# A recommendation tower on one core: transposes behind later look-ups, the first look-up of the next unit between the gram steps, index conversions at other look-ups

## The chip, the cores and the metric

The kernel runs on one core of one Trainium2 chip. The metric is the device time of one execution in microseconds (us). Before the change the median of three runs is 389.03 us (387.62 to 390.66).

## The reference

For 2048 samples the reference fetches 26 embedding rows of 128 numbers each, one from each of 26 tables, by the sample's 26 indices. Together with a dense vector of 128 numbers that makes 27 vectors a sample. It forms all 351 dot products of two different vectors of a sample, puts the dense vector ahead of them and once more behind them, and sends the 607 numbers through a tower of three layers:

```
e = stack([tbl_0[ids[:, 0]], ..., tbl_25[ids[:, 25]]], axis=1)
combined = concatenate([dense[:, None, :], e], axis=1)          # 2048 x 27 x 128
inter = einsum('bfd,bgd->bfg', combined, combined)[:, iu, ju]   # 351 pairs, f < g
h = concatenate([dense, inter, dense], axis=1)                  # 2048 x 607
h = maximum(h @ W_top1 + b_top1, 0)                             # 512
h = maximum(h @ W_top2 + b_top2, 0)                             # 256
y = h @ W_top3                                                  # 1
```

## The kernel before

The samples are worked on in 8 units (u = 0 to 7) of 256, each of two tiles t of 128. The 16 larger tables are read by **gathers**: GpSimd issues one indirect DMA a table and tile (line 305), 256 in all, into `emb`. TensorE turns four gathered vectors at a time (a **transpose group**, `turn`, line 598), and ScalarE copies the result into `embT` (`turned`, line 450). The ten smallest tables lie in SBUF; their rows are fetched on TensorE by ten **look-ups** a unit (`look_up`, line 578): 16 matmuls of a table's two halves with a one-hot matrix `hot`. VectorE makes that matrix in eight compares (`make_hot`, line 332) from indices that ScalarE has turned into floating point numbers, two tables at a time (`to_float`, line 424; five such conversions a unit, which this text calls chunk 0 to 4: chunk c serves the look-ups 2c and 2c+1). ScalarE copies each look-up's result into `embT` as well (`looked_up`, line 444).

When `embT` of a unit is complete, TensorE makes the pair products in four **gram steps** (`grams`, line 607), two a tile; ScalarE copies each out (`gram_out`), the result goes to DRAM and comes back regrouped, and a unit later the tower's first layer (two halves, `layer_1`), second and third layer follow.

Nothing is scheduled automatically: every engine has its instructions written out in order, with semaphores between them. TensorE's order for unit u, from 1 to 6, is: gram step (0,0), half 0 of layer 1 of unit u-1, gram step (0,1), half 1 of layer 1, gram step (1,0), layer 2, gram step (1,1), then look-ups 0 to 9 of unit u+1 with transpose groups between them, then layer 3. Unit 0 has no tower ahead of it and has look-ups 0 and 1 of unit 1 between its gram steps. Unit 7 has no look-ups behind it.

The waits that matter here are these. A look-up waits for its one-hot matrix (`hot_made`), and for ScalarE to have copied out the look-up two before it (`op_free`; there are two PSUM banks). VectorE may make the matrix of look-up k+2 when look-up k is done (`op_full`; there are two matrices) and when the chunk of its indices has been converted (`idx_float`). On ScalarE, chunk 1 of unit u+1 is converted right behind the copy of gram step (1,1) of unit u (line 556). The first gram step of a unit waits for the copy of look-up 9 and of the transposes of tile 0. A gather waits for the transposes of the unit before from the same place.

Of the kernel before, what the change touches and what calls it, by code (L numbers as in the profile page):

```python
# [10 lines left out]
def dlrm_tower_kernel(nc, dense, ids, ids_hot, tables, tables_hot, w_top1, b_top1, w_top2, b_top2, w_top3, scratch, out):  # L11
# [10 lines left out]
    NX = len(tables_hot)  # L22
# [36 lines left out]
    with ctx:  # L59
# [111 lines left out]
        def read_step(eng, read):  # L171

            step, f, n, c, at = read
            eng.dma_start(pairs[at:at + n, c, :].rearrange("p (j r) -> p j r", r=R),  # L174
                          bass.AP(scratch.tensor, (f * FX + f + step) * R, [[(FX + 1) * R, n], [32 * FX * R, J], [1, R]])
                          ).then_inc(s_pairs[c], 16)

        T_AFTER = {0: (0, 0), 1: (0, 1), 2: (0, 2), 3: (0, 3), 4: (1, 0), 5: (1, 1), 6: (1, 2), 7: (1, 3)}
        T_FIRST = {1: (0, 0), 2: (0, 1), 4: (0, 2), 5: (0, 3), 7: (1, 0), 9: (1, 1)}
        T_LATE = [(1, 2), (1, 3)]  # L180
        FLOAT_AFTER = {1: 2, 3: 3, 5: 4}
        PIECE_AFTER = {0: 2, 1: 3, 2: 4, 3: 5}
        PAIRS_AFTER = 7
        assert NC == 5
# [235 lines left out]
        def _(act):  # L420
# [15 lines left out]
            def cut_piece(i):  # L436
                src, hi, _ = piece_of(i)
                if i == PIECES - 1:
                    act.wait_ge(s_sum, 1)
                else:  # L440
                    act.wait_ge(s_piece[i], PIECE_COMES[i])
                copy(hi, src).then_inc(w_hi_done, 1)
# [7 lines left out]
            def turned(u, t, g):  # L450
                vectors = GROUPS[g]
                n = number(u, t, g)
                of_b = embT[:, t, 0:P * F].rearrange("p (b f) -> p f b", f=F)
                if g == 0:
                    act.wait_ge(s_dense, 16 * (u + 1))
                    copy(of_b[:, 0, :].rearrange("p (j q) -> p j q", q=Q), denseT[:, :, t * Q:(t + 1) * Q])
                act.wait_ge(tp_full[n % 2], n // 2 + 1)
                copy(of_b[:, 1 + vectors[0]:2 + vectors[-1], :],
                     tp[n % 2][:, 0:len(vectors) * P].rearrange("p (f b) -> p f b", b=P)).then_inc(tp_free[n % 2], 1)

            def gram_out(u, t, b):
                if u and t == 0 and b == 0:

                    act.wait_ge(s_scratch, u * 32)
                act.wait_ge(gp_full[b], u * TILES + t + 1)
                at = t * Q + b * QB
                copy(gram[:, :, at:at + QB].rearrange("p f r -> p r f"),
                     gp[b][:, 0:QB * F].rearrange("p (q f) -> p q f", f=F)).then_inc(gp_free[b], 1)
# [7 lines left out]
            def cut_chunk(c):  # L476
                act.wait_ge(s_pairs[c], U * READS_OF[c] * 16)
                rows = chunk_rows(c)
                copy(pairs_hi[rows, c, :], pairs[rows, c, :]).then_inc(pairs_hi_done, 1)
# [13 lines left out]
            def hidden_1(u, a):  # L493
                act.wait_ge(l1_full, 2 * u + a + 1)
                half = slice(2 * a, 2 * a + 2)
                nc.scalar.activation(flat(h_hi[:, half, :]), wp[a][:, :], ACT.Relu).then_inc(h_hi_done, 1)  # L496

            def hidden_2(u):
                act.wait_ge(l2_full, u + 1)
                for a in range(M2):  # L500
                    nc.scalar.activation(h2[:, a, :], wp[0][:, a * N:(a + 1) * N], ACT.Relu, bias=b2[:, a:a + 1]
                                         ).then_inc(h2_done, 1)

            def result(u):
                act.wait_ge(l3_full, u + 1)
                copy(y[:, u * TILES:(u + 1) * TILES], wp[1][:, 0:TILES]).then_inc(y_done, 1)
# [16 lines left out]
            for u in range(U):  # L523
                if u + 1 == U:
                    gram_out(u, 0, 0)
                    hidden_1(u - 1, 0)
                    gram_out(u, 0, 1)
                    hidden_1(u - 1, 1)
                    gram_out(u, 1, 0)
                    hidden_2(u - 1)  # L530
                    gram_out(u, 1, 1)
                    result(u - 1)
                    act.wait_ge(pairs_cut, u)
                    act.wait_ge(s_scratch, (u + 1) * 32)
                    for read in READS[1::2]:
                        read_step(act, read)
                    for c in range(ZC):
                        cut_chunk(c)
                    break
                gram_out(u, 0, 0)  # L540
                if u:
                    hidden_1(u - 1, 0)
                gram_out(u, 0, 1)
                if u:
                    hidden_1(u - 1, 1)
                else:
                    for t, g in T_LATE:
                        turned(0, t, g)
                    cut_piece(0)
                gram_out(u, 1, 0)  # L550
                if u:
                    hidden_2(u - 1)
                else:
                    cut_piece(1)
                gram_out(u, 1, 1)
                to_float(u + 1, 1)
                for k in range(NX):
                    looked_up(u + 1, k)
                    if k in T_AFTER:
                        turned(u + 1, *T_AFTER[k])  # L560
                    if k in FLOAT_AFTER:
                        to_float(u + 1, FLOAT_AFTER[k])
                    elif k == NX - 3:
                        to_float(u + 2, 0)
                    if u == 0 and k in PIECE_AFTER:
                        cut_piece(PIECE_AFTER[k])
                    if k == PAIRS_AFTER:
                        cut_pairs(u)
                if u:
                    result(u - 1)  # L570
# [6 lines left out]
        def _(pe):  # L577
            def look_up(v, k):
                n = v * NX + k
                pe.wait_ge(hot_made, n + 1)  # L580
                wait(pe, op_free[n % 2], (n - 2) // 2 + 1)
                if v == 0:
                    pe.wait_ge(tab_lo_done, k + 1)
                for c in range(VC):
                    for part_of in (tab_hi, tab_lo):
                        last = nc.tensor.matmul(op[n % 2][:, 0:N], part_of[:, k, c, :], hot[n % 2][:, c, :],  # L586
                                                start=(c == 0 and part_of is tab_hi),
                                                stop=(c == VC - 1 and part_of is tab_lo))
                last.then_inc(op_full[n % 2], 1)
# [75 lines left out]
            def layer_1(u, a):  # L665
                if a == 0:
                    pe.wait_ge(w_lo_done, PIECES)
                    pe.wait_ge(dense_cut, u + 1)
                    pe.wait_ge(pairs_cut, u + 1)
                    wait(pe, h2_done, u * M2)  # L670
                else:
                    wait(pe, y_done, u)
                for i in range(2):
                    last = block_1(u, 2 * a + i)
                last.then_inc(l1_full, 1)
# [24 lines left out]
            for u in range(U):  # L700
                if u + 1 == U:
                    grams(u, 0, 0)
                    layer_1(u - 1, 0)
                    grams(u, 0, 1)
                    layer_1(u - 1, 1)
                    grams(u, 1, 0)
                    layer_2(u - 1)
                    grams(u, 1, 1)
                    layer_3(u - 1)
                    last_dense()  # L710
                    break
                grams(u, 0, 0)
                if u:
                    layer_1(u - 1, 0)
                else:
                    look_up(1, 0)
                grams(u, 0, 1)
                if u:
                    layer_1(u - 1, 1)
                else:  # L720
                    for t, g in T_LATE:
                        turn(0, t, g)
                grams(u, 1, 0)
                if u:
                    layer_2(u - 1)
                else:
                    look_up(1, 1)
                grams(u, 1, 1)
                for k in range(NX):
                    if u or k > 1:  # L730
                        look_up(u + 1, k)
                    if k in T_AFTER:
                        turn(u + 1, *T_AFTER[k])
                if u:
                    layer_3(u - 1)
# [66 lines left out]
```

## Time and profile before

| | us |
|---|---|
| median of three runs | 389.03 |
| profiled execution, its own time | 385.76 |
| its span, first to last instruction | 384.0 |
| TensorE (PE) busy | 332.1 |
| GpSimd (POOL) busy | 254.6 |
| ScalarE (ACT) busy | 213.7 |
| VectorE (DVE) busy | 188.4 |

All numbers of the profile are of one execution. The units' first gram steps start at 47.3, 96.8, 138.0, 179.4, 221.2, 264.7, 304.7 and 345.1 us of the span, so that a unit takes some 40 to 43 us; the last 23 us belong to the tower of unit 7. A busy TensorE is counted with the modelled ends of its matmuls, which overlap: in the rows a matmul of 256 columns lasts 0.28 us and the next begins 0.12 us after it.

### The profile page before, as it was taken

The page shows a single profiled execution, that of the slowest core. Times are in us where ns is not written, and L with a number is a line of the kernel's source. Part 1 is how long each engine was busy: PE and PEld are TensorE (multiplying, and loading weights), DVE is VectorE, ACT ScalarE, POOL GpSimd, SP SyncE. Part 2 cuts the span into 40 slices and gives each one's busy share as a digit, 9 for nine tenths or more (in the row PEclk, how much of TensorE's full clock was granted, in tenths as well). Part 3 has the DMA queues.
Part 4 walks back from the last instruction along what each step waited for, and adds up shares of the span by engine and source line. Part 5 has one row for each costly group of instructions (what it writes and reads, how often), then busy time and mean ns, then how long its engine had stood idle before and what let it go on. Part 6 is the DMA issues. An engine that isn't in the chain of part 4 may idle for free.

```text
span 384.0 us, 14390 instructions
## 1 busy us (share of the span) xinstructions
PE 332.1 (86%) x6272; PEld 317.8 (83%) x6272; DVE 188.4 (49%) x702; ACT 213.7 (56%) x303; POOL 254.6 (66%) x264
## 2 busy tenths in 40 slices
PE   0768769669889999999899979999999999999747
PEld 0768658659879998998799969999899989998747
DVE  0869642676417851587128721576248822850111
ACT  3477542766337842785258813785378626873212
POOL 5877777777777777777777777777777777600000
PEclk9996996898999999999999989999999999999958
DMA  7996742853225532553345522553354424400220
GB/s 191 248 237 176 199 159 67 267 173 105 85 72 204 158 106 71 194 149 97 80 151 149 160 80 72 199 152 103 86 189 124 127 59 171 125 0 5 103 75 1
DMA packets 33123, 49.64 MB, mean 129 GB/s; under 512 B 18275, under 2 KB 19939, under 8 KB 33061
## 3 DMA queue, kind: packets, MB, share of 16 engines
q1 hardware_dynamic: 23977, 31.75, 26.8%
q0 software_dynamic: 8192, 16.79, 16.4%
q8 instruction: 49, 0.80, 0.8%
q10 hardware_dynamic: 891, 0.18, 0.2%
q14 instruction: 14, 0.11, 0.1%
HBM read 38.21 MB, written 10.49 MB: 127 GB/s over the span
## 4 chain that ended last, share of the span: by engine, by line
PE 49%; POOL 33%; issue 12%; DMA 3%; ACTq 1%; ACT 1%; DVE 0%; SPq 0%
POOL emb L305 33%; PE op L586 21%; PE wp L595 12%; PE gp L615 8%; PE tp L604 4%; DMA emb<-in_tbl,idx 1%; DMA scratch<-gram 1%; PE wp L690 1%; ACTq L174 1%; DMA idx<-in_ids 1%; PE op L628 0%; PE op L629 0%; PE op L630 0%; PE tp L628 0%; PE tp L630 0%
## 5 line engine op out<-in xcount | busy, mean ns | idle before, releaser
L305 POOL DMA_INDIRECT emb<-in_tbl,idx x256 | 253.8, 992 | 79.5 <-issue 76.8
L586 PE MATMUL op<-hot,tab_hi 125*128 125x256 f32 x640 | 170.7, 302 | 27.2 <-DVE hot L342 25.0
L342 DVE TENSOR_SCALAR hot<-idx_hot 125x256 fp32r<-125x256 f32 x640 | 148.8, 303 | 74.5 <-PE op L586 64.7
L586 PE MATMUL op<-hot,tab_lo 125*128 125x256 f32 x640 | 163.9, 292 | 0.9 <-issue 0.9
L586 PEld LDWEIGHTS op<-hot,tab_hi 125*128 125x128 f32 x640 | 127.7, 200 | 30.3 <-DVE hot L342 15.1
L586 PEld LDWEIGHTS op<-hot,tab_lo 125*128 125x128 f32 x640 | 128.0, 200 | 1.1 <-issue 1.1
L422 ACT ACTIVATE embT<-tp 128x512 f32<-128x512 f32 x64 | 83.6, 1310 | 0.5 <-PE tp L604 0.5
L422 ACT ACTIVATE embT<-op 128x256 f32<-128x256 f32 x80 | 55.5, 694 | 30.0 <-PE op L586 28.9
L615 PE MATMUL gp<-embT 128*32 128x27 f32 x4096 | 54.4, 197 | 13.0 <-issue 8.7
L615 PEld LDWEIGHTS gp<-embT 128*32 128x32 f32 x4096 | 45.9, 111 | 22.1 <-issue 17.7
L422 ACT ACTIVATE gram<-gp 128x432 f32<-128x432 f32 x32 | 30.2, 944 | 58.3 <-PE gp L615 58.3
L604 PE MATMUL tp<-ident,emb 128*128 128x128 f32 x256 | 39.3, 278 | 0.3 <-DMA emb<-in_tbl,idx 0.3
L361 DVE SCALAR_TENSOR_TENSOR h_lo<-wp,h_hi 128x512 fp32r<-128x512 f32 x14 | 9.7, 691 | 59.7 <-ACT h_hi L496 50.3
L429 ACT ACTIVATE idx_hot<-idx_hot,less_row 125x512 f32<-125x512 int32 x40 | 27.7, 694 | 12.9 <-DMA idx_hot<-in_ids_hot 12.9
L604 PEld LDWEIGHTS tp<-ident,emb 128*128 128x128 f32 x256 | 30.4, 143 | 0.6 <-DMA emb<-in_tbl,idx 0.5
L595 PE MATMUL wp<-pairs_lo,wz_hi 117*128 117x256 f32 (+1 forms) x84 | 24.0, 285 | 0.5 <-issue 0.5
L595 PE MATMUL wp<-pairs_hi,wz_hi 117*128 117x256 f32 (+1 forms) x84 | 24.0, 286 | 0.0
L595 PE MATMUL wp<-pairs_hi,wz_lo 117*128 117x256 f32 (+1 forms) x84 | 24.0, 285 | 0.0
L496 ACT ACTIVATE h_hi<-wp 128x512 fp32r<-128x512 f32 x14 | 8.4, 598 | 27.0 <-PE wp L595 27.0
L595 PEld LDWEIGHTS wp<-pairs_hi,wz_lo 117*128 117x128 f32 (+1 forms) x84 | 16.2, 193 | 0.6 <-issue 0.6
L595 PEld LDWEIGHTS wp<-pairs_lo,wz_hi 117*128 117x128 f32 (+1 forms) x84 | 16.4, 195 | 0.0
L595 PE MATMUL wp<-h_hi,w_hi 128*128 128x256 f32 x56 | 16.3, 291 | 0.0
(87 smaller groups left out, 253.1 us busy)
## 6 DMA issues: line engine op xcount, KB each, us to landing
idx_hot<-in_ids_hot SPq DMA_DIRECT2D x40, 256.0 KB
scratch<-gram SPq DMA_DIRECT2D x8, 864.0 KB
emb<-in_tbl,idx POOLq DMA_INDIRECT x256
scratch<-gram SPq DMA_DIRECT2D x8, 416.0 KB
spare<-scratch SPq DMA_DIRECT2D x83, 27.0 KB
emb<-in_tbl SPq DMA_DIRECT2D x4, 448.0 KB
gram<-in_tbl SPq DMA_DIRECT2D x3, 448.0 KB
spare<-in_tbl SPq DMA_DIRECT2D x3, 448.0 KB
```

The source lines that it names most:

```text
L174: eng.dma_start(pairs[at:at + n, c, :].rearrange("p (j r) -> p j r", r=R), bass.AP(scratch.tensor, (f * FX + f + step) * R, [[(FX + 1) * R ...
L305: nc.gpsimd.indirect_dma_start(emb[t][:, f, :], None, tables[f], bass.IndirectOffsetOnAxis(ap=idx[:, u * TILES + t, f:f + 1], axis=0),).th ...
L342: last = nc.vector.tensor_scalar(hot[n % 2][:, c, :], ids_of, float(c), None, ALU.is_equal)
L361: nc.vector.scalar_tensor_tensor(flat(h_lo[:, half, :]), wp[a][:, :], 0.0, flat(h_hi[:, half, :]).bitcast(fp32), ALU.max, ALU.subtract).th ...
L422: return nc.scalar.activation(dst, src, ACT.Copy)
L429: nc.scalar.activation(ids_of, ids_of.bitcast(i32), ACT.Identity, bias=less_row[0:VP, :]).then_inc(idx_float, 1)
L496: nc.scalar.activation(flat(h_hi[:, half, :]), wp[a][:, :], ACT.Relu).then_inc(h_hi_done, 1)
L586: last = nc.tensor.matmul(op[n % 2][:, 0:N], part_of[:, k, c, :], hot[n % 2][:, c, :], start=(c == 0 and part_of is tab_hi), stop=(c == VC ...
L595: last = nc.tensor.matmul(o, w, x, start=(i == 0), stop=(i == len(all_) - 1))
L604: last = nc.tensor.transpose(tp[n % 2][:, i * P:(i + 1) * P], emb[t][:, f, :], ident[:, :])
L615: last = nc.tensor.matmul(gp[b][32 * j:32 * j + 32, q * F:(q + 1) * F], embT[:, t, at:at + 32], embT[:, t, at:at + F], start=True, stop=True)
L690: last = nc.tensor.matmul(wp[1][:, i:i + 1], h2[:, k, i * P:(i + 1) * P], w3[:, k:k + 1], start=(k == 0), stop=(k == M2 - 1))
```

## The change

The table that places the transpose groups puts them behind look-ups 2 to 9 instead of 0 to 7. In units 1 to 6, look-up 0 of the next unit is issued behind half 1 of layer 1, ahead of gram step (1,0), instead of behind gram step (1,1). On ScalarE, the conversions of chunks 2, 3 and 4 stand behind look-ups 0, 1 and 4 instead of 1, 3 and 5, and that of chunk 0 of the unit after next behind look-up 5 instead of 7. The conversion of chunk 1 keeps its place.

```diff
-        T_AFTER = {0: (0, 0), 1: (0, 1), 2: (0, 2), 3: (0, 3), 4: (1, 0), 5: (1, 1), 6: (1, 2), 7: (1, 3)}
+        T_AFTER = {2: (0, 0), 3: (0, 1), 4: (0, 2), 5: (0, 3), 6: (1, 0), 7: (1, 1), 8: (1, 2), 9: (1, 3)}
...
-        FLOAT_AFTER = {1: 2, 3: 3, 5: 4}
+        FLOAT_AFTER = {0: 2, 1: 3, 4: 4}
+        FLOAT_NEXT = 5
...
                     if k in FLOAT_AFTER:
                         to_float(u + 1, FLOAT_AFTER[k])
-                    elif k == NX - 3:
+                    elif k == FLOAT_NEXT:
                         to_float(u + 2, 0)
...
                 if u:
                     layer_1(u - 1, 1)
+                    look_up(u + 1, 0)
...
                 grams(u, 1, 1)
                 for k in range(NX):
-                    if u or k > 1:
+                    if k > (1 if u == 0 else 0):
                         look_up(u + 1, k)
                     if k in T_AFTER:
                         turn(u + 1, *T_AFTER[k])
```

TensorE in unit 1, from gram step (1,0) on; only rows that wait for something are shown, `gp` is a gram step, `op` a look-up (its number is the bank, `hot0` and `hot1` the one-hot matrices), `tp` a transpose group, `wp` a layer. Before:

```order
L615 MATMUL gp0<-embT 32x27 [waits op_free1,op_free0,gp_free0,tp_free1,tp_free0]
...
L595 MATMUL wp0<-h_hi,w2_hi 128x256 [waits h_cut]
...
L615 MATMUL gp1<-embT 32x27 [waits gp_free1]
...
L586 MATMUL op0<-hot0,tab_hi 128x256 [waits op_free0,hot_made]
...
L604 MATMUL tp0<-ident,emb0 128x128 [waits tp_free0,s_emb0_0]
...
L586 MATMUL op1<-hot1,tab_hi 128x256 [waits op_free1,hot_made]
...
L604 MATMUL tp1<-ident,emb0 128x128 [waits tp_free1,s_emb0_1]
...
L586 MATMUL op0<-hot0,tab_hi 128x256 [waits op_free0,hot_made]
```

The same stretch with the change (line numbers are one or more higher), from look-up 0 on:

```order
L587 MATMUL op0<-hot0,tab_hi 128x256 [waits op_free0,hot_made]
...
L616 MATMUL gp0<-embT 32x27 [waits op_free1,op_free0,gp_free0,tp_free1,tp_free0]
...
L596 MATMUL wp0<-h_hi,w2_hi 128x256 [waits h_cut]
...
L616 MATMUL gp1<-embT 32x27 [waits gp_free1]
...
L587 MATMUL op1<-hot1,tab_hi 128x256 [waits op_free1,hot_made]
...
L587 MATMUL op0<-hot0,tab_hi 128x256 [waits op_free0,hot_made]
...
L605 MATMUL tp0<-ident,emb0 128x128 [waits tp_free0,s_emb0_0]
```

Look-up 0 has moved ahead of gram step (1,0); behind gram step (1,1) one look-up (1) instead of two, and no transpose group, stands ahead of look-up 2.

ScalarE in unit 1, from the copy of gram step (1,1) on. Before:

```order
L422 ACTIVATE gram<-gp1 128x16x27 [waits gp_full1]
L429 ACTIVATE idx_hot1<-idx_hot1,less_row 125x512 [waits s_idx_hot1]
L422 ACTIVATE embT<-op0 128x2x128 [waits op_full0]
L422 ACTIVATE embT<-denseT 128x128 [waits s_dense]
L422 ACTIVATE embT<-tp0 128x4x128 [waits tp_full0]
L422 ACTIVATE embT<-op1 128x2x128 [waits op_full1]
```

With the change:

```order
L423 ACTIVATE gram<-gp1 128x16x27 [waits gp_full1]
L430 ACTIVATE idx_hot1<-idx_hot1,less_row 125x512 [waits s_idx_hot1]
L423 ACTIVATE embT<-op0 128x2x128 [waits op_full0]
L430 ACTIVATE idx_hot2<-idx_hot2,less_row 125x512 [waits s_idx_hot2]
L423 ACTIVATE embT<-op1 128x2x128 [waits op_full1]
L430 ACTIVATE idx_hot3<-idx_hot3,less_row 125x512 [waits s_idx_hot3]
```

The conversion of chunk 1 (`idx_hot1`) stands where it stood, behind the copy of the last gram step; chunks 2 and 3 have come forward to where transposes were copied. VectorE's order is the same in both kernels; the piece of it that matters is this one of unit 1, the matrix of look-up 2 of the next unit:

```order
L342 TENSOR_SCALAR hot0<-idx_hot1 125x256 [waits idx_float,op_full0]
L342 TENSOR_SCALAR hot0<-idx_hot1 125x256 x7
```

It needs chunk 1 and the end of look-up 0, and these rows are unmoved.

## Rows read from the trace of the kernel before

**Rows 1.** The page: busy time of engines (share of span), and the chain's shares.

```profile
PE 332.1 (86%) x6272; PEld 317.8 (83%) x6272; DVE 188.4 (49%) x702; ACT 213.7 (56%) x303; POOL 254.6 (66%) x264
PE 49%; POOL 33%; issue 12%; DMA 3%; ACTq 1%; ACT 1%; DVE 0%; SPq 0%
```

**Rows 2.** The chain of waits, unit 5: start us, us, what.

```profile
283.32 1.92 PE op L586 x16
285.24 0.44 PE tp L604 x4
285.68 1.92 PE op L586 x16
```

**Rows 3.** Timeline, unit 4: start us, us, engine, line, work [idle before, releaser].

```profile
240.82 0.28 PE L586 MATMUL op<-hot,tab_hi 125*128 125x256 f32 x1
241.09 0.96 ACT L422 ACTIVATE gram<-gp 128x432 f32<-128x432 f32 x1 [1.16 <-PE gp L615]
241.84 0.69 ACT L429 ACTIVATE idx_hot<-idx_hot,less_row 125x512 f32<-125x512 int32 x1
242.94 1.81 DVE L342 TENSOR_SCALAR hot<-idx_hot 125x256 fp32r<-125x256 f32 x8 [6.57 <-PE op L586]
```

**Rows 4.** Timeline, unit 0, behind gram step (1,1).

```profile
66.08 1.09 PE L604 MATMUL tp<-ident,emb 128*128 128x128 f32 x8
67.12 0.69 ACT L429 ACTIVATE idx_hot<-idx_hot,less_row 125x512 f32<-125x512 int32 x1
67.91 1.82 DVE L342 TENSOR_SCALAR hot<-idx_hot 125x256 fp32r<-125x256 f32 x8 [5.32 <-ACT idx_hot L429]
69.79 0.58 PE L586 MATMUL op<-hot,tab_hi 125*128 125x256 f32 x1 [2.61 <-DVE hot L342]
```

**Rows 5.** Timeline, unit 1 and unit 3, at look-up 0.

```profile
112.82 0.39 PE L586 MATMUL op<-hot,tab_hi 125*128 125x256 f32 x1
113.63 0.69 ACT L429 ACTIVATE idx_hot<-idx_hot,less_row 125x512 f32<-125x512 int32 x1
...
197.08 0.39 PE L586 MATMUL op<-hot,tab_hi 125*128 125x256 f32 x1
198.30 0.68 ACT L429 ACTIVATE idx_hot<-idx_hot,less_row 125x512 f32<-125x512 int32 x1
```

**Rows 6.** Timeline, the first gram step of units 5 and 7.

```profile
264.67 1.82 PE L615 MATMUL gp<-embT 128*32 128x27 f32 x128 [0.19 <-issue]
345.13 1.28 PE L615 MATMUL gp<-embT 128*32 128x27 f32 x128 [0.18 <-issue]
```

**Rows 7.** The waits: engine, line, releaser, us in total, times, longest.

```profile
PE gp L615 <- ACT embT L422: 1.6, 3, 1.0
PE tp L604 <- DMA emb<-in_tbl,idx: 0.3, 1, 0.3
```

**Rows 8.** Timeline, TensorE's idle time put down to issue, and the page's queue 8.

```profile
114.14 0.39 PE L586 MATMUL op<-hot,tab_lo 125*128 125x256 f32 x1 [0.93 <-issue]
150.01 0.25 PE L615 MATMUL gp<-embT 128*32 128x27 f32 x3 [0.73 <-issue]
q8 instruction: 49, 0.80, 0.8%
```

**Rows 9.** Timeline, two of TensorE's waits in the first units.

```profile
27.12 0.36 PE L586 MATMUL op<-hot,tab_hi 125*128 125x256 f32 x1 [1.77 <-issue]
50.61 0.39 PE L586 MATMUL op<-hot,tab_hi 125*128 125x256 f32 x1 [1.45 <-DVE hot L342]
```

**Rows 10.** Busy time in stretches: PE, PEld, DVE, ACT, POOL, granted clock, DMA.

```profile
28.60:31.60 3.00, 2.01 (x10) 1.60 (x8) 2.66 (x8) 1.83 (x4) 2.39 (x3) 0.50 0.83 190
50.70:53.70 3.00, 3.00 (x118) 2.87 (x122) 1.99 (x9) 0.00 (x0) 2.24 (x3) 1.00 0.24 71
69.80:72.80 3.00, 3.00 (x14) 3.00 (x15) 2.43 (x9) 2.30 (x4) 2.39 (x3) 0.50 0.99 325
```

**Rows 11.** The gathers, line 305: duration ns min/median/max, first and last start.

```profile
L305 POOL DMA_INDIRECT emb<-in_tbl,idx x256: 940/947/1768, 3.2 to 333.7; - x128
```

## The prediction

> **What bounds the kernel now.** I read the page's busy times first, then the chain of waits, then the timeline where the change touches it. TensorE is busy 86% of the span, GpSimd 66%, ScalarE 56% [rows 1]. The chain has TensorE with 49% and GpSimd with 33%: it passes through the gathers up to about 170 us of the span and is TensorE alone from there. The gathers are no tighter a bound than that says: 256 of them start between 3.2 and 333.7 us [rows 11], 330.5 / 255 = 1.30 us apart, 41.5 us for a unit's 32, and TensorE's unit takes 40 to 43 us. The one wait of TensorE for gathered vectors is 0.3 us [rows 7]. So from unit 1 on what TensorE loses, the run loses.
>
> Inside the look-up stage a look-up occupies TensorE for 1.92 us and a transpose group for 0.44, and they follow each other without a gap [rows 2]: ten look-ups and eight groups are 22.7 us. What is moved inside this stage costs TensorE nothing by itself. The question is what each piece now has to wait for.
>
> **Look-up 2 against its one-hot matrix: +10.6 us.** The matrix of look-up 2 needs chunk 1 of the indices, which ScalarE converts behind the copy of gram step (1,1), and the change leaves it there. Count from the start of the first look-up behind gram step (1,1). In unit 4 that is 240.82; the copy starts at 241.09, the conversion runs from 241.84 to 242.53 [rows 3], 1.71 us after the start. Before, nobody noticed: VectorE waited for the end of look-up 0 and began the matrix at 242.94, later than the conversion.
>
> What follows when look-up 0 is already done stands in unit 0, where look-ups 0 and 1 lie between the gram steps in both kernels. There the conversion ends at 67.12 + 0.69 = 67.81, VectorE, idle for 5.32 us and released by just this conversion, begins at 67.91, works 1.82 us, and TensorE's look-up 2 starts at 69.79 after an idle time put down to VectorE [rows 4]. From the end of the conversion to the look-up: 1.98 us.
>
> The change makes units 1 to 6 like that. Look-up 0 is over, only look-up 1 (1.92 us) stands ahead of look-up 2, and both transpose groups that stood there have moved behind. Look-up 2 can begin 1.71 + 1.98 = 3.69 us after the first look-up's start instead of 1.92: a loss of 1.77 us a unit, 6 x 1.77 = 10.6. The earliest conversion ends 1.50 after the start (unit 1: 112.82, 113.63 + 0.69), the latest 1.90 (unit 3: 197.08, 198.30 + 0.68) [rows 5], so the ends are 6 x 1.56 = 9.4 and 6 x 1.96 = 11.8. Queued behind the waiting look-up are all later look-ups, transposes and the next unit's gram steps; nothing on TensorE can pass it. After it the old rhythm holds: the next matrix (1.8 us) is made during look-up 2 and its transpose group (2.36 us).
>
> **ScalarE's queue: no stall of its own.** Look-up 2 also needs the copy of look-up 0, which now comes right behind that conversion, some 2.4 us after the start, earlier than the matrix at 3.7. The conversions of chunks 2 and 3 fall into TensorE's new wait. The other two share a step with a look-up copy and a transpose copy, as three conversions of a unit did before.
>
> **The end of the stage: -1.1 us.** Behind look-up 9 TensorE ran layer 3 and then waited for the copy of look-up 9; 0.19 and 0.18 us of idle time stand ahead of a unit's first gram step [rows 6]. Transpose group (1,3) now lies between, 0.44 us, and covers it: 6 x 0.19 = 1.1. Ends: nothing, and 1.7 if the start of that step gains another 0.1 us.
>
> **Unit 0: +0.4.** Two transpose groups ran in 1.09 us at 66.08, in front of a wait of 2.61 us [rows 4], free of charge. Two now stand behind look-ups 8 and 9, where TensorE is the bound. One costs its 0.44; the other falls into the wait for the copy of look-up 9, the longest of that kind, 1.0 us [rows 7].
>
> **The gathers: -0.3.** Transposes come later, so gathered vectors may too: the 0.3 us go. A gather waits for the transposes of the unit before, which move by some 4 us; where that holds GpSimd up, TensorE, now slower than 41.5 us a unit, does not need the vectors as early. I take nothing for it.
>
> **Instruction delivery in the gram steps: -0.8.** TensorE has idle pieces put down to "issue": among them 0.93 us just behind gram step (1,1) of unit 1 and 0.73 at the end of gram step (1,0) of unit 2. The page's instruction queue moved 49 packets, 0.80 MB, so about 16 KB each [rows 8]. A gram step issues 128 weight loads and 128 matmuls in under 2 us, a look-up 32 in as long. A look-up put in front of gram step (1,0) gives the delivery time in the stretch where these two pieces lie, and shifts all that follows by 32 instructions, so that a piece can reappear in another unit. Both gone is -1.7; both come back elsewhere is 0; I take the middle. The Trainium skill ("Runtime: NRT & Kernel Launch", section on instruction fetch mechanics) says that a crossing from one 16 KB block to the next is mostly hidden, as the sequencer dispatches more slowly than the blocks are filled. By that these pieces are not a matter of delivery, the term is 0 and the sum 0.8 higher; the two rows speak against it.
>
> **The clock: +1.5.** After idle times of 1.77 and 2.61 us the granted clock of the next microseconds was 0.50, the lower level of 1.2 GHz; after 1.45 us it stayed at 1.00 [rows 4, 9, 10]. The new idle time counts as 1.77 less the 0.16 us by which a matmul's modelled end outlasts its turn (0.28 against 0.12): 1.61 us, between those rows and nearer to neither. In the stretch from 69.80, at the lower level, TensorE was never idle and made 14 matmuls of look-ups in 3.00 us [rows 10], 0.21 us each, where a look-up makes 16 in 1.92 [rows 2]: at that level a look-up is 1.5 us dearer. I take one such fall in six; ends: none, and all six, 6 x 1.5 = 9.0.
>
> **The sum.** 10.6 - 1.1 + 0.4 - 0.3 - 0.8 + 1.5 = +10.3 us. On the profiled execution's own 385.76 that is 396.1. This execution lies 3.3 below the median of the three runs, 389.03, and below the fastest of them, 387.62; on the median it is **399**, 2.6% slower.
>
> **The rivals.**
>
> *The clock falls in every stall* (chance 0.14). The mechanism is that of the last term, with the idle time always on the wrong side of the limit. For it: 1.61 us is short of the 1.77 row by 0.16, and late conversions as in unit 3 make it 1.8. Against it: 1.45 us did nothing. 10.3 - 1.5 + 9.0 = 17.8, some **407**.
>
> *The gram steps speed up* (0.09), which would end at no loss. A gram step takes 1.82 us in unit 5 and 1.28 in unit 7 [rows 6]. If delivery of instructions is what stretches them, and a look-up ahead brings the two steps of tile 1 to the pace of the last unit, that is 12 x 0.54 = 6.5 us back: 389.03 + 10.3 - 6.5 = 392.8; if all four steps follow, 24 x 0.54 = 13.0 and 386. It decides from about 1.3 us a step on. Against it: step (1,1) already has a layer of 3 us ahead of it and is no faster for that, and in unit 7 the gathers are over, which the change cannot imitate.
>
> *The stall is not there* (0.05): the matrix is ready in time, because something lets chunk 1 be converted before the copy of gram step (1,1). It would have to end 1.77 us earlier, ahead of the step's last matmuls. Then -1.1 + 0.4 - 0.3 - 0.8 = -1.8 and 387.2. The order of ScalarE speaks plainly against it.
>
> My forecast, with no to two falls of the clock, has 0.72.
>
> **How the numbers follow.** The forecast's own range: 9.4 - 1.7 + 0.4 - 0.3 - 1.7 = +6 at the low end; 11.8 + 0.4 and two falls of the clock, 3.0, +15 at the high end: 395 to 404 on the median. For 8 in 10 I reach into the clock rival above and to the weaker gain of the gram rival below, and allow for the spread of the runs shown (387.62 to 390.66): 393.5 to 406. About 1%, 3.9 us, is what a measurement of this kernel can tell from no change. Slower by more than that: the forecast and the clock rival, 0.86, less 0.03 for low ends. Within 1%: most of the other two rivals and that rest, 0.13. Faster: only if the stall is missing and the gram steps gain as well, 0.04.
>
> **What would show it.** In the profile after, units 1 to 6: VectorE's eight compares for look-up 2 must be released by the index conversion, not by a look-up, six times more than before (two waits on it, 9.9 us, are there now); TensorE must have about 1.6 us of idle time put down to VectorE ahead of look-up 2, with its start 3.5 to 3.9 us behind the first look-up's; the idle time ahead of a unit's first gram step must be gone. The granted clock behind each stall tells the first rival, the length of gram steps (1,0) and (1,1) the second. The prediction is wrong if look-up 2 follows look-up 1 without a gap, or if the gap is there and the span is still no longer.

## The result, and the profile after

The changed kernel takes 397.23 us (median of 4 runs, 395.39 to 400.12) where the kernel before, in the same comparison, takes 389.85 (387.62 to 391.86): ratio 1.0252 [1.0201, 1.0303]. It is slower by 7.4 us. Ratios here and below leave disturbed runs out; the medians beside them are of all runs, so that the two need not agree to the last digit. The profiled execution took 395.39 us, its span is 393.4.

The page after: busy time of the engines, the chain's shares, and two groups (busy us, mean ns of one, idle time just before and what ended most of it).

```profile
PE 334.3 (85%) x6272; PEld 318.6 (81%) x6272; DVE 186.1 (47%) x702; ACT 210.9 (54%) x303; POOL 255.7 (65%) x264
PE 72%; DMA 8%; DVE 6%; ACT 6%; issue 4%; SPq 3%; ACTq 1%; DVEq 0%
L587 PE MATMUL op<-hot,tab_hi 125*128 125x256 f32 x640 | 173.4, 306 | 40.6 <-DVE hot L343 39.6
L343 DVE TENSOR_SCALAR hot<-idx_hot 125x256 fp32r<-125x256 f32 x640 | 146.6, 301 | 85.8 <-ACT idx_hot L430 61.0
```

The same counts of instructions as in [rows 1], and nearly the same busy times: no work has been added. The chain tells where the time lies. GpSimd, 33% of it before, is gone from it; VectorE and ScalarE, 0% and 1% before, have 6% each. The waits name them (engine, line, releaser, us in total, times, longest):

```profile
DVE hot L343 <- ACT idx_hot L430: 61.0, 8, 9.0
PE op L587 <- DVE hot L343: 39.6, 19, 12.2
POOL emb L306 <- PE tp L605: 0.6, 2, 0.3
```

Before, the first two were:

```profile
DVE hot L342 <- ACT idx_hot L429: 9.9, 2, 5.3
PE op L586 <- DVE hot L342: 25.0, 9, 12.1
```

VectorE is released by the index conversion 8 times instead of 2, the six more that were foretold, and TensorE waits for a one-hot matrix 14.6 us longer: 9.4 in units 1 to 6, 1.3 in unit 0, and 3.9 ahead of the first gram step, which starts no later for it. No transpose waits for gathered vectors, and the third line shows GpSimd held up by the moved transposes for 0.6 us only (0.9 before). (The 61 us of VectorE cost nothing by themselves: most of it is VectorE having no work during the gram steps.) Unit 1 shows the mechanism in five rows of the timeline (start us, us, engine, line, work [idle before, releaser]):

```profile
117.68 0.39 PE L587 MATMUL op<-hot,tab_hi 125*128 125x256 f32 x1
...
118.12 0.96 ACT L423 ACTIVATE gram<-gp 128x432 f32<-128x432 f32 x1 [1.51 <-PE gp L616]
...
118.87 0.68 ACT L430 ACTIVATE idx_hot<-idx_hot,less_row 125x512 f32<-125x512 int32 x1
...
119.65 2.62 DVE L343 TENSOR_SCALAR hot<-idx_hot 125x256 fp32r<-125x256 f32 x11 [8.81 <-ACT idx_hot L430]
...
121.59 0.39 PE L587 MATMUL op<-hot,tab_hi 125*128 125x256 f32 x1 [1.74 <-DVE hot L343]
```

Look-up 1 begins at 117.68. Chunk 1 is converted from 118.87 to 119.55, VectorE, idle for 8.81 us, begins the matrix at 119.65, and look-up 2 starts at 121.59, 3.91 us after look-up 1 and after 1.74 us of idle time. The chain runs through just these pieces. The other five units:

```profile
165.01 0.39 PE L587 MATMUL op<-hot,tab_hi 125*128 125x256 f32 x1 [1.69 <-DVE hot L343]
208.63 0.39 PE L587 MATMUL op<-hot,tab_hi 125*128 125x256 f32 x1 [1.40 <-DVE hot L343]
249.66 0.39 PE L587 MATMUL op<-hot,tab_hi 125*128 125x256 f32 x1 [1.37 <-DVE hot L343]
291.80 0.38 PE L587 MATMUL op<-hot,tab_hi 125*128 125x256 f32 x1 [1.27 <-DVE hot L343]
333.65 0.42 PE L587 MATMUL op<-hot,tab_hi 125*128 125x256 f32 x1 [1.95 <-DVE hot L343]
```

With the 1.74 of unit 1 that is 9.42 us of idle time, and with 0.16 each for the modelled end of the matmul before, 10.4 us. Behind the waits, the busy time in stretches of 3 us (PE, PEld, DVE, ACT, POOL, granted clock, DMA), units 1 to 6:

```profile
122.30:125.30 3.00, 3.00 (x16) 3.00 (x15) 1.37 (x7) 0.39 (x1) 2.23 (x3) 0.50 0.66 226
166.70:169.70 3.00, 3.00 (x17) 3.00 (x16) 2.04 (x8) 2.06 (x3) 2.18 (x3) 0.50 0.50 142
209.00:212.00 3.00, 3.00 (x28) 3.00 (x27) 2.59 (x12) 1.16 (x3) 2.10 (x3) 1.00 0.74 279
250.00:253.00 3.00, 3.00 (x28) 3.00 (x27) 2.59 (x12) 1.12 (x3) 2.08 (x4) 1.00 0.78 285
292.20:295.20 3.00, 3.00 (x27) 3.00 (x27) 2.59 (x13) 1.19 (x3) 2.13 (x3) 1.00 0.74 271
334.00:337.00 3.00, 3.00 (x16) 3.00 (x15) 1.33 (x7) 0.00 (x0) 1.45 (x2) 0.50 0.73 269
```

Behind the waits of 1.74, 1.69 and 1.95 us the granted clock is 0.50, the level of 1.2 GHz, and 16 or 17 matmuls fit where 27 or 28 fit behind the waits of 1.40, 1.37 and 1.27. Three falls, then, where the prediction took one.

The units' first gram steps now start at 46.96, 99.17, 142.98, 186.38, 228.49, 269.52, 311.65 and 355.02 us, and the last matmul ends at 391.30 (before: 381.85). The difference of 9.45 us between the two profiled executions is therefore: start of unit 0, -0.37; unit 0, +2.70; units 1 to 6, 255.85 against 248.29, +7.56; unit 7, -0.44.

### The profile page after: what moved, and what is told of

Same layout as the page of the kernel before. It is cut to its first block, busy times and chain, and to the rows that moved or that the text cites. A ratio compares the mean times of both kernels' runs of the same rounds, so it can differ in the third digit from the quotient of the medians.

```text
span 393.4 us, 14390 instructions
## 1 busy us (share of the span) xinstructions
PE 334.3 (85%) x6272; PEld 318.6 (81%) x6272; DVE 186.1 (47%) x702; ACT 210.9 (54%) x303; POOL 255.7 (65%) x264
## 4 chain that ended last, share of the span: by engine, by line
PE 72%; DMA 8%; DVE 6%; ACT 6%; issue 4%; SPq 3%; ACTq 1%; DVEq 0%
PE op L587 32%; PE wp L596 16%; PE gp L616 13%; PE tp L605 6%; DVE hot L343 5%; DMA idx_hot<-in_ids_hot 4%; DMA scratch<-gram 2%; ACT gram L423 2%; ACT embT L423 1%; SPq L174 1%; ACT idx_hot L430 1%; PE wp L691 1%; DMA spare<-in_tbl 1%; DVE tab_lo L348 1%; SPq L205 1%
## 5 line engine op out<-in xcount | busy, mean ns | idle before, releaser
L587 PE MATMUL op<-hot,tab_hi 125*128 125x256 f32 x640 | 173.4, 306 | 40.6 <-DVE hot L343 39.6
L343 DVE TENSOR_SCALAR hot<-idx_hot 125x256 fp32r<-125x256 f32 x640 | 146.6, 301 | 85.8 <-ACT idx_hot L430 61.0
L587 PE MATMUL op<-hot,tab_lo 125*128 125x256 f32 x640 | 166.2, 294 | 0.0
L587 PEld LDWEIGHTS op<-hot,tab_hi 125*128 125x128 f32 x640 | 129.1, 202 | 45.1 <-DVE hot L343 31.4
L587 PEld LDWEIGHTS op<-hot,tab_lo 125*128 125x128 f32 x640 | 129.7, 203 | 0.0
```

What stands on the lines that cost most here:

```text
L343: last = nc.vector.tensor_scalar(hot[n % 2][:, c, :], ids_of, float(c), None, ALU.is_equal)
```

## The experiments

Theory: look-up 2's matrix is late because chunk 1 is converted behind the copy of gram step (1,1), and this is the whole loss. The rivals: the moved transposes hold up the gathers; the moved look-up costs something by itself; the gram steps change their pace.

### 1. The conversion of chunk 1 alone

Changed kernel with chunk 1 converted ahead of the copy of gram step (1,1):

```diff
-                gram_out(u, 1, 1)
                 to_float(u + 1, 1)
+                gram_out(u, 1, 1)
```

> The changed kernel with one edit: ScalarE converts chunk 1 of the next unit ahead of the copy of gram step (1,1) instead of behind it. Theory (look-up 2 waits for its one-hot matrix, and that for this conversion): the compares for look-up 2 can start while gram step (1,1) runs, TensorE has no idle time ahead of look-up 2 in units 1 to 6. The six idle times in the changed kernel's trace are 1.74, 1.69, 1.40, 1.37, 1.27 and 1.95 us, together 9.4, with 6 x 0.16 us of hidden lengthening 10.4; the three falls of the clock behind them (some 1.2 us each) go as well: 397.2 - 10.4 - 3.6 = about 383 us, 380 to 386, clearly below both kernels. Rival (what costs the time is the crowding of transposes and conversions on ScalarE, or the later transposes): 397, within 1%.

Measured: 382.13 us (380.04 to 385.94, 4 runs), ratio to the kernel before 0.9857 [0.9770, 0.9945]. Two exchanged lines take off 15 us (1.0252 to 0.9857). Its timeline and, last, the busy time of a stretch, unit 1:

```profile
113.55 0.72 ACT L430 ACTIVATE idx_hot<-idx_hot,less_row 125x512 f32<-125x512 int32 x1
114.89 0.98 ACT L423 ACTIVATE gram<-gp 128x432 f32<-128x432 f32 x1 [0.61 <-PE gp L616]
...
114.38 1.83 DVE L343 TENSOR_SCALAR hot<-idx_hot 125x256 fp32r<-125x256 f32 x8 [6.25 <-ACT idx_hot L430]
...
114.70:120.70 6.00, 6.00 (x52) 5.96 (x51) 5.16 (x23) 4.93 (x8) 4.78 (x5) 1.00 0.74 268
```

The conversion lies during gram step (1,1), the matrix is ready at 116.21, 1.47 us behind the start of look-up 1 (114.74) and before its end, and TensorE runs without a gap at full clock. No unit from 1 to 6 has a wait for VectorE or a clock fall there. 15 us is more than the wait itself (10.4). In the two traces units 1 to 6 are 12.3 us shorter (243.56 against 255.85): the waits and the three falls, 1.5 us each, go, 1.6 us of waiting for gathered vectors come in, and the gram steps take 1.2 us longer. Another 2.7 us lie in unit 0, where the edit moves the conversion too and where a fall of the clock is missing; that this part is the edit's is not shown. The conversions of chunks 2, 3 and 4 stand here as in the changed kernel, and the transposes and look-up 0 too. That the late conversion causes the loss is shown by this.

The other way, with chunk 1 still later:

```diff
                 gram_out(u, 1, 1)
-                to_float(u + 1, 1)
                 for k in range(NX):
                     looked_up(u + 1, k)
+                    if k == 0:
+                        to_float(u + 1, 1)
```

> The changed kernel with the conversion of chunk 1 put one copy further back, behind the copy of look-up 0. Theory: the wait for look-up 2's matrix grows by the 0.43 us by which that copy holds the conversion up, from about 1.6 to 2.0 us of idle time: 6 x 0.43 = 2.6 us; and the clock, which fell behind three of the six waits in the changed kernel's trace, falls behind five or six of them, 2 to 3 times 1.3 us more: 402 to 403 us. If the clock does not depend on the length of this wait, 400. Rival (the matrix is not what look-up 2 waits for): 397.

Measured: 405.42 us (402.53 to 406.70, 4 runs), ratio 1.0434 [1.0369, 1.0498]. Unit 1, timeline:

```profile
119.56 0.74 ACT L423 ACTIVATE embT<-op 128x256 f32<-128x256 f32 x1
120.06 1.29 ACT L430 ACTIVATE idx_hot<-idx_hot,less_row 125x512 f32<-125x512 int32 x2
...
122.73 0.38 PE L588 MATMUL op<-hot,tab_hi 125*128 125x256 f32 x1 [2.14 <-DVE hot L343]
```

The copy of look-up 0 now stands in front; the six waits are 2.14, 2.16, 1.93, 2.00, 1.90 and 1.91 us, 2.6 longer in sum than after the change, and the clock fell behind five of them (not behind the 2.16 in unit 2) and once more behind an idle time of 1.63 us put down to issue in unit 4. The wait follows the conversion in both directions. The medians differ by 8.2 us, some 2.4 more than expected. In the two traces units 1 to 6 differ by 10.3 (266.17 against 255.85): 2.6 are the waits and 2.0 idle time put down to issue; the rest goes with three more falls of the clock, one of them twice as long as the others.

The same exchange of lines in the kernel before, where look-up 2 waits for look-up 0 and not for the conversion:

> The kernel before with chunk 1 converted ahead of the copy of gram step (1,1). Theory: before the change nobody waits for that conversion in units 1 to 6; in unit 0 VectorE does (5.3 us), but what follows there waits for pieces of the weights: 387 to 388, at most 1.5 us below the kernel before. Rival (the conversion's place alone brings what e1 brought against the kernel before, 6 us): 382.

Measured: 386.22 us (384.31 to 390.83, 12 runs), ratio 0.9972 [0.9936, 1.0008]. No change that can be told; in these kernels the conversion's place has a price only where somebody waits for it.

### 2. The parts of the change by themselves

The look-up alone: the kernel before with look-up 0 ahead of gram step (1,0) (the two TensorE lines of the diff), transposes and conversions as they were.

> The kernel before with only look-up 0 moved ahead of gram step (1,0); transposes and conversions stand where they stood, so that transpose groups (0,0) and (0,1) lie around look-up 1, ahead of look-up 2. Theory: look-up 2 can start 3.5 to 3.9 us after the end of gram step (1,1) as in the changed kernel, but 2 x 0.44 us of transposes now fill part of that: idle time 0.5 to 1.0 us a unit, put down to VectorE, instead of 1.3 to 1.9, and too short for a fall of the clock; 6 x 0.9 = 5.3 us over the kernel before, less 0.8 for instruction delivery: 394 us, 392 to 396, between the two kernels. Rival (transposes' place): 389 to 390, as before. Rival (the look-up's place costs all of it): 397.

Measured: 391.87 us (388.61 to 395.12, 10 runs), ratio 1.0075 [1.0030, 1.0120]. Unit 1 in the timeline, and a wait of the whole run:

```profile
120.80 0.39 PE L586 MATMUL op<-hot,tab_hi 125*128 125x256 f32 x1 [0.89 <-DVE hot L342]
...
PE tp L604 <- DMA emb<-in_tbl,idx: 3.6, 3, 2.0
```

The six waits are 0.89, 0.78, 0.81, 0.46, 0.69 and 0.49 us, sum 4.1: with the old table two transpose groups of 0.44 us [rows 2] still stand ahead of look-up 2 and take up about 0.9 of each wait. None was followed by a clock fall. The waits for gathered vectors, the last line, are 3.3 us more than before, 2.0 of it in unit 0. The time came out just under the expected 392 to 396. So the look-up's move makes a stall by itself, and the transposes' move, taking the last cover away, more than doubles it (9.4) and brings it to the length at which the clock fell in three units of six.

The look-up put back, all else as changed:

> The changed kernel with look-up 0 put back behind gram step (1,1); the transposes stay behind look-ups 2 to 9 and the conversions at their new places. Theory: look-up 0 and look-up 1 cover the matrix of look-up 2 again (it starts when look-up 0 ends, 2.1 us after the first look-up's start, and takes 1.9; two look-ups take 3.84): 0.2 us idle a unit at most, no fall of the clock: 390 us, 387 to 392, within 1% of the kernel before. Rival (the place of the transposes costs the time): 397.

Measured: 383.97 us (380.90 to 388.64, 10 runs), ratio 0.9872 [0.9820, 0.9923]. The expectation missed by 6 us on the good side: I had counted only the loss that goes, and not that the rest of the change is a gain. What part of the rest:

> The kernel before with only the table of the transposes changed (behind look-ups 2 to 9); look-up 0 and all conversions where they were. What is to be told: which part of e2 (384.0 against 388.0 of the kernel before) brought its 4 us, more than the 1.0 us that the prediction gave to the later transposes. Theory (the transposes do it, by covering the wait for the last copy and by moving what stands ahead of the gram steps): 384, as e2, 382 to 386. Rival (the earlier conversions do it): 387 to 388, as before.

The kernel before with the new table of transposes as its only change: 386.15 us (380.63 to 387.92, 12 runs), ratio 0.9905 [0.9848, 0.9962], about -3.7 us (-1.5 to -5.9 by the interval), and probably most of what the kernel with the look-up put back gains; the two intervals overlap. In its trace units 1 to 6 take 244.86 us against 248.29 before, no unit waits for gathered vectors, the idle time at the end of the stage is gone, idle time put down to issue in these units is 2.9 instead of 5.6 us, and the clock fall at 226.48 us of the kernel before is missing.

Both together, the look-up back and chunk 1 early:

> e2 (look-up 0 behind gram step (1,1), transposes and conversions as in the change) with chunk 1 converted ahead of the copy of gram step (1,1). Theory: in e2 the matrix of look-up 2 is held by the end of look-up 0 and not by the conversion, so nothing changes in units 1 to 6: 384, within 1.5 us of e2, slower than e1 (382.1) by what the place of look-up 0 brings once its matrix is free. Rival (the early conversion brings time by itself): 381 or below.

Measured: 384.35 us (381.41 to 390.97, 12 runs), ratio 0.9927 [0.9887, 0.9968]. TensorE's order is that of the kernel with the look-up put back. Against this kernel the one of experiment 1 differs only in the place of look-up 0; 0.9857 and 0.9927 have intervals that overlap, so whether the moved look-up is worth anything once its matrix is in time is not settled.

### 3. Why later transposes gain: issue or gathers

In the trace of the kernel before, five idle times of TensorE are put down to issue in units 1 to 6, those ahead of a unit's first gram step aside: 0.93, 0.73 [rows 8], 0.32, 1.40 and 2.22 us. Counted from 0 along TensorE's recorded instructions, weight loads included, each lies at place 193 or 194 of a block of 256. If a block's instructions arrive late there, a shift of the list moves them. The kernel before with 40 matmuls of one column at the start, 160 instructions more (each is recorded as two weight loads and two matmuls):

```diff
+            for i in range(40):
+                nc.tensor.matmul(tp[0][:, 0:1], ident[:, :], ident[:, 0:1], start=True, stop=True)
             for k in range(NX):
                 look_up(0, k)
```

> The kernel before with 40 extra matmuls of one column at the very start of TensorE's list, where it waits 12 us for the first one-hot matrix; they write nothing that is read, and shift every later instruction by 160 places. Theory (TensorE's idle pieces put down to issue lie where a block of 256 instructions ends and the next has not arrived): the pieces behind gram step (1,1) of unit 1, in (1,0) of unit 2, in (0,1) of unit 3 and in (0,0) of unit 4 go, and others come at the end of gram step (1,1) of unit 3, in (1,0) of unit 4, behind (0,0) of unit 5 and in (1,1) of unit 7; by the lengths of the stretches between block ends in the trace of before their sum falls by some 2 us, with the fall of the clock in unit 4 some 3: 385, 383.5 to 387. Rival (the idle pieces have another cause, tied to the place in the kernel): same places, 388.

Measured: 388.27 us (385.81 to 389.19, 12 runs), ratio 1.0027 [0.9993, 1.0060]. The idle times at the five old places in the program are gone, and three new ones, of 0.40 to 1.42 us, stand in units 4 and 5, again at place 193 or 194 of the longer list. So the place goes with the block. The time did not follow: it is not the 383.5 to 387 that theory expected. The waits of this run:

```profile
PE tp L604 <- DMA emb<-in_tbl,idx: 9.3, 6, 2.6
...
POOL emb L305 <- DVE tab_lo L347: 4.9, 1, 4.9
```

GpSimd started its gathers for tile 1 once 4.9 us late, and TensorE, now with less idle time of its own, waited for gathered vectors, 9.3 us where the kernel before waited 0.3 [rows 7]: 4.3 in unit 0 and 1.2 to 1.3 in each of units 1 to 4, whose lengths are 41.5, 41.5, 41.2 and 42.1 us, about the pace of the gathers. In units 1 to 6, 247.88 us against 248.29, there are 3.3 us less of idle time put down to issue and 4.6 us more of waiting for vectors.

The same shift with the new table of transposes:

> e8 and e6 together: the kernel before with the 40 extra matmuls at the start of TensorE's list and the transposes behind look-ups 2 to 9. In e8 the four idle pieces put down to issue went, others came, and TensorE waited 9.3 us for gathered vectors instead. Theory (the gathers are a second bound close behind TensorE; later transposes give them room): those waits are gone, and the shift now brings the 2 us that the trace of e6 lets expect of it: 384, 382.5 to 385.5. Rival (the shift brings nothing anyway): 386, as e6. Rival (gathers still bind): waits for vectors of several us in the trace, 387 to 388.

Measured: 388.43 us (383.13 to 391.69, 12 runs), ratio 0.9959 [0.9911, 1.0006]. Again a late start of the gathers (4.3 us), but no wait of TensorE for them: the later transposes give that room. One idle time of 2.05 us put down to issue in unit 1, with a lower clock behind it until 106.9 us, made that unit 44.78 us long. The 384 that theory expected did not come: the shift brought nothing that can be told.

And with 33 such matmuls in the kernel of experiment 1:

> e1 (the changed kernel with chunk 1 converted ahead of the copy of gram step (1,1)) with 33 extra matmuls of one column at the start of TensorE's list, a shift by 132 instructions, which by the trace of e1 makes the sum of its idle pieces least. Theory: at most 1.7 us less than e1's 382.1; its trace has waits of 0.9 and 0.7 us for gathered vectors already, which may take that back: 381 to 382. Rival: 384 or more, no better than e2.

Measured: 382.67 us (381.44 to 391.61, 6 runs), ratio 0.9874 [0.9824, 0.9923], no better than experiment 1. Units 1 to 5 take 41.2 to 41.5 us, and TensorE waits three times for gathered vectors, 0.8 to 1.1 us each. This is the second bound, just behind TensorE.

To see that bound moved, gathers left out, from the kernel before and from the one with the new table:

> The kernel before, leaving out every fourth gather from unit 1 on (64 - 8 = 56 of the 256; the vectors of unit 0 stay in their place, so that the products of later units are those of other rows); transposes and all else as they were. Theory (in the kernel before the gathers cost some 3 us, though this one trace shows 0.3, and later transposes brought e6 its gain by giving them room): 386, as e6, 384.5 to 387. Rival (gathers cost the kernel before nothing, the gain of e6 lies elsewhere): 388 to 389, as before.

> e6 (transposes behind look-ups 2 to 9, nothing else changed), leaving out the same 56 gathers. Theory: e6 already has room for its gathers: no more than 1 us below e6, 385 to 386.5, so that e11 and e12 come out alike. Rival: the gain against e6 is as large as that of e11 against the kernel before, since it comes from the lighter DMA traffic: 383.

Measured: 383.06 us (380.91 to 387.35, 6 runs), ratio 0.9866 [0.9813, 0.9919], and 384.45 (381.23 to 388.68, 6 runs), ratio 0.9892 [0.9832, 0.9952]. With fewer gathers the table of transposes makes no difference, as theory expected if room for the gathers were its whole gain. But both came out below their expectation, the first by 3 us, and I do not count it as shown: the edit changed something else too. Unit 3 of the first of the two, timeline of TensorE and GpSimd:

```profile
187.74 0.94 POOL L305 DMA_INDIRECT emb<-in_tbl,idx  x1 [0.30 <-issue]
198.68 1.16 POOL L305 DMA_INDIRECT emb<-in_tbl,idx  x1 [9.99 <-PE tp L604]
...
190.13 1.29 PE L615 MATMUL gp<-embT 128*32 128x27 f32 x128
194.57 1.29 PE L615 MATMUL gp<-embT 128*32 128x27 f32 x128
```

Between two gathers 10.9 us apart, gram steps (1,0) and (1,1) take 1.29 us, as one of unit 7 of the kernel before does (1.28), instead of 1.82 as in its unit 5 [rows 6]. The same run has more idle time put down to issue (7.2 us in units 1 to 6 against 5.6, with a clock fall behind 2.24 us of it). What the later transposes gain, room for the gathers, fewer late instructions or a clock fall missed, stays open in its shares. Idle time put down to issue also differs between kernels with one and the same order on TensorE (2.6 us with the look-up put back, 4.9 with chunk 1 early besides), so that a single profile cannot decide it.

## Why the prediction held, and which of its terms did not

**The main step held.** Look-up 2 was to lose 1.77 us a unit, 10.6 in all; it lost 10.4. Look-up 2's start was put 3.5 to 3.9 us behind look-up 1's: 3.91 in unit 1, 3.54 in unit 4 (246.12 to 249.66), and outside in unit 5 with 3.44 and in unit 6 with 4.13. ScalarE made no stall of its own: the copy of look-up 0 was over at 120.12 us in unit 1, before the matrix. The releasers are those named. Experiment 1 shows the cause by taking away the lateness alone, the later conversion by adding to it, and the look-up alone shows that the two transpose groups ahead of look-up 2 had to go as well for its full length. The estimate came from unit 0 of the kernel before, where the same stall already stood [rows 4]; that was the right place to look.

**The end of the stage held.** The -1.1 us is there, -1.3 in the trace: the idle time ahead of the first gram steps of units 2 to 7 was 1.27 us in sum and is gone. In unit 5 that step now follows layer 3 with no idle time.

```profile
268.64 0.95 PE L691 MATMUL wp<-w,spare 128*128 128x1 f32 x8
269.52 1.63 PE L616 MATMUL gp<-embT 128*32 128x27 f32 x128
```

**The clock term was too small.** +1.5 for one fall in six; there were three, 4.6 us. The price of a fall was right, 1.5 us: from the start of look-up 2 to the next unit's first gram step units 1, 2 and 6 take 21.4 us, the three without a fall 19.9. The number of falls was not. The rival in which every stall brings a fall did not come true, but it was not far: the waits came out on both sides of what the clock bore. How long a wait may be, no row settles: 1.45 us of idle time in unit 0 was followed by 1.00 before [rows 9, 10] and by 0.50 after,

```profile
50.25 0.39 PE L587 MATMUL op<-hot,tab_hi 125*128 125x256 f32 x1 [1.45 <-DVE hot L343]
...
50.60:53.60 3.00, 3.00 (x16) 2.89 (x14) 1.73 (x8) 0.00 (x0) 2.08 (x4) 0.50 0.29 92
```

and with chunk 1 still later, a wait of 2.16 us was followed by 1.00. The fall that the kernel before had, at 226.48 us, was not in the sum either; it is gone, so that the two traces differ by two falls, some 3 us.

**Unit 0** was +0.4 and is +2.70 in the trace, 52.21 against 49.51; some 1.4 of that is the fall just shown, whose wait is the same in both kernels. The rest, 1.3 us, is idle time, 13.4 us in sum against 12.1. How much of it comes from the change stays open: the look-up alone, whose unit 0 is that of the kernel before, has 51.40 us there, and the kernel with the look-up put back, whose unit 0 is that of the changed kernel, 53.06.

**Instruction delivery was too small** in the trace, and this made up for the clock. It stood at -0.8; idle time put down to issue in units 1 to 6 fell by 3.8, from 5.6 us to these three pieces:

```profile
156.09 0.38 PE L616 MATMUL gp<-embT 128*32 128x27 f32 x20 [0.36 <-issue]
...
193.38 0.26 PE L616 MATMUL gp<-embT 128*32 128x27 f32 x7 [0.65 <-issue]
...
288.21 0.21 PE L616 MATMUL gp<-embT 128*32 128x27 f32 x1 [0.75 <-issue]
```

Two of the five pieces were counted, 0.93 and 0.73; the three others were left out of the sum. The reason given, a look-up ahead of gram step (1,0), covers no more than the term did: the look-up alone leaves 4.5 us, and the transposes alone 2.9. What the transposes share in the rest one trace of each kernel does not settle, as said above. The Trainium skill ("Runtime: NRT & Kernel Launch", section on instruction fetch mechanics) says that the step from one block of instructions to the next is mostly hidden. The shifted list speaks against that for gram steps: the idle times, up to 2.22 us, moved with the blocks; but what a kernel loses by them was not won back by the shifts tried.

The 0.3 us of waiting for gathered vectors is gone as foretold.

**The gram steps as a rival** fell, and so did the rival without a stall. The 24 gram steps of units 1 to 6 take 43.0 us in sum before and 42.4 after, idle time left out, where the rival needed 6.5 us or more. Their pace goes with the gathers that run beside them, as the 1.29 us without gathers shows.

**The sum**: +10.3 against +7.4 measured, ratio 1.026 against 1.0252 [1.0201, 1.0303]. The trace of the profiled execution is 9.6 us longer than that of before, 7.6 of it in units 1 to 6: 10.4 of stall, some 3 of clock (three falls against the one before), -1.3 at the end of the stage, -0.3 of waiting for vectors and -3.8 of issue make 8.0. So the stall was foreseen, and the closeness of the sum is luck: the clock and unit 0 were put 1.5 and 2.3 us too low, and so was what idle time at issue gives back, by 3.0 us.

## What to carry to other kernels

When a step is moved forward in one engine's list, follow what it uncovers: the next step now needs its own operand earlier, and that operand's chain (here conversion, compare, look-up) stands in other engines' lists, where nothing has moved. Look first for a stretch of the old trace where that situation already occurs; its rows gave the size of the stall to 0.2 us. The mend costs two lines: with chunk 1 converted ahead of the copy of the last gram step, this kernel is some 1.4% faster than the one before (0.9857 [0.9770, 0.9945]) instead of 2.5% slower. With the look-up simply put back it is as fast (0.9872 [0.9820, 0.9923]), so that no run shows a gain from moving the look-up itself. The next bound is the gathers:

```profile
L306 POOL DMA_INDIRECT emb<-in_tbl,idx x256: 940/947/1847, 3.1 to 336.4; - x128
PE tp L605 <- DMA emb<-in_tbl,idx: 1.6, 2, 0.9
```

They start from 3.1 to 336.4 us of its span of 378.3, one behind the other, and TensorE waits for them twice, 1.6 us.

## What the runs showed of the hardware that was not expected

- Gram steps of 128 weight loads and 128 matmuls take 1.29 us with no gather running and 1.5 to 2.1 us beside gathers (1.52 in unit 4 after the change, 2.09 in unit 1 of experiment 1). What they share with the gathers no run here shows.
- TensorE's idle times put down to issue, 0.3 to 2.2 us in units 1 to 6, lie at one place (193 or 194) of a block of 256 instructions and move when 160 instructions are put ahead; with them moved, the time stayed the same (1.0027 [0.9993, 1.0060]).
- A wait of 1.45 us may or may not be followed by the lower clock: it was after the change, and was not before. One of 2.16 us was not. A wait on TensorE ahead of look-ups, of 1.45 to 2.16 us, therefore had two prices here: itself, or itself and 1.5 us more.
